# Convolution along the batch as Toeplitz block products, and the context's upper halves read in place from float32

**Profiler page.** One profiled execution on the slowest core, in us unless ns is written; L12 is line 12 of the kernel. 1 busy time (PEld: TensorE's weight loads), 2 busy tenths in 40 slices (PEclk: granted clock), 3 DMA queues, 4 the chain that ended last, 5 costly groups with the idle time before them and its releaser, 6 DMA issues. The chain is left out here.

```text
span 2596.7 us, 60962 instructions
## 1 busy us (share of the span) xinstructions
PE 2265.9 (87%) x24786; PEld 1731.6 (67%) x24786; DVE 1794.7 (69%) x3417; ACT 1187.5 (46%) x2108; POOL 1142.2 (44%) x951
## 2 busy tenths in 40 slices
PE   5988889998786969699898999999899899978997
PEld 4666677777443646477787777777777777755454
DVE  5898987777343558588787877878788788841434
ACT  5767767675112224354454454445445445420111
POOL 4333444331432223355455555545455445530563
PEclk9999999999897769899999999999999999988998
DMA  5535554552311000100000000000000000010441
GB/s 162 171 100 164 157 158 116 152 157 65 120 46 41 1 0 1 70 26 26 26 2 26 26 26 26 26 2 25 26 26 25 26 2 26 2 33 36 118 127 47
DMA packets 91223, 156.51 MB, mean 60 GB/s; under 512 B 14661, under 2 KB 70690, under 8 KB 90682
## 3 DMA queue, kind: packets, MB, share of 16 engines
q1 hardware_dynamic: 84794, 140.14, 17.6%
q0 software_dynamic: 6144, 12.30, 1.9%
HBM read 89.94 MB, written 25.58 MB: 44 GB/s over the span
## 5 line engine op out<-in xcount | busy, mean ns | idle before, releaser
L1803 POOL TENSOR_TENSOR gc_pl<-gc_s 128x896 bf16<-128x896 f32 x192 | 320.0, 1681 | 289.6 <-ACT gc_s L1992 289.6
L2061 DVE SCALAR_TENSOR_TENSOR gc_s<-ps,gc_rk,gc_mask 128x224 f32<-128x224 f32 x768 | 304.5, 444 | 122.3 <-PE ps L1867 105.1
L1792 POOL TENSOR_TENSOR gc_sql<-x_chan 128x512 bf16<-128x512 f32 (+1 forms) x192 | 196.1, 1021 | 298.6 <-ACT x_chan L1981 298.6
L1845 PE MATMUL ps<-gc_wh,gc_chl 128*128 128x128 bf16 x3072 | 285.8, 219 | 2.1 <-DVE gc_vb L2046 1.2
L1882 PE MATMUL ps<-gc_vb,gc_s 128*112 128x129 bf16 (+1 forms) x3072 | 283.9, 220 | 0.1
L1867 PE MATMUL ps<-qbuf,gc_kh 128*128 (+1 forms) x1536 | 247.7, 262 | 33.6 <-issue 21.9
L1981 ACT ACTIVATE x_chan<-ps,cols 128x512 f32<-128x512 f32 (+1 forms) x192 | 129.1, 672 | 322.4 <-PE ps L1833 322.4
L1882 PEld LDWEIGHTS ps<-gc_vb,gc_s 128*112 128x112 bf16 x3072 | 274.5, 130 | 0.5 <-POOL gc_pl L1803 0.2
L1882 PE MATMUL ps<-gc_vb,gc_pl 128*112 128x129 bf16 x1536 | 271.9, 219 | 0.0
L1845 PE MATMUL ps<-gc_wl,gc_chl 128*128 128x128 bf16 x1536 | 267.0, 219 | 0.0
L408 POOL TENSOR_TENSOR ll_cl<-ll_c,ll_ch 128x1000 bf16<-128x1000 f32 x48 | 107.6, 2241 | 352.6 <-ACT ll_ch L660 352.6
(11 more groups left out here) (250 smaller groups left out, 5783.8 us busy)
## 6 DMA issues: line engine op xcount, KB each, us to landing
ll_c<-in_ctx_t SPq DMA_DIRECT2D x48, 500.0 KB, 6.5
ll_kk<-ll_kh SPq DMA_DIRECT2D x384, 62.5 KB, 2.3
gc_chl<-ctx_split SPq DMA_DIRECT2D x32, 750.0 KB, 5.6
ll_kk<-ll_kl POOLq DMA_DIRECT2D x192, 62.5 KB, 2.3
ctx_split<-ll_ch SPq DMA_DIRECT2D x48, 250.0 KB, 6.1
ctx_split<-ll_cl SPq DMA_DIRECT2D x48, 250.0 KB, 6.2
e_wtb<-e_rows SPq DMA_DIRECT2D x24, 448.0 KB, 5.0
e_w<-in_w1b SPq DMA_DIRECT2D x8, 736.0 KB, 4.3
```

Of the source, the lines that this page charges most:

```text
L1792: pool.tensor_tensor(sql[:, group(g)], sq[:, group(g)], sqh[:, group(g)], ALU.subtract).then_inc(sq_ready, 1)
L1803: pool.tensor_tensor(pl[:, h, lo:hi, :], s[:, h, lo:hi, :], high_of(h, lo, hi, 0, QN), ALU.subtract).then_inc(p_ready, 1)
L1845: m = pe.matmul(ps[:, BANK[(g + 1) % 2], t % GT * GD:(t % GT + 1) * GD], chl[:, x, p1, c, t * P:(t + 1) * P], (wh, wl)[p2][:, 1, c, k * GD ...
L2061: m = v.scalar_tensor_tensor(s[:, k % 2, t, :].rearrange("p (a q) -> p a q", q=S), ps[:, SC_BANK[j % 2], o:o + QN].rearrange("p (a q) -> p ...
```

**Old kernel.**

| what | value |
|---|---|
| time, median of 3 runs | 2598.25 us (2595.37 to 2600.16) |
| profiled execution: its own time, its span | 2598.46 us, 2596.7 us |
| PE, DVE, ACT, POOL busy | 87%, 69%, 46%, 44% |
| mean granted clock of PE, share of full speed | 0.949 |
| bytes moved by DMA | 156.51 MB |

**Reference program.**

```python
# block 1: gated long convolution along the batch axis (l = 16), per channel
up = einsum('lbd,ed->lbe', layernorm(x), W_in) + b_in
x0, x1, v = split(short_conv3(up), 3)           # depthwise, three taps
v = v * x1
y = irfft(rfft(v, 2*l) * rfft(k, 2*l), 2*l)[..., :l] + v * conv_bias
x = norm(x + (y * x0) @ W_out)
# block 2: linear attention over the context, 16 heads, 64 features each
k1 = relu(heads(ctx @ Wk.T + bk) @ Wkf.T) * mask;  vv = heads(ctx @ Wv.T + bv)
q1 = relu(heads(x @ Wq.T + bq) @ Wqf.T)
out = (q1 @ (k1.T @ vv)) / (q1 @ sum(k1) + 1e-8);  x = norm(x + out @ Wo.T + bo)
# block 3: experts; block 4: self-attention
# block 5: grouped attention over the same context, its own Wk, Wv
# block 6: experts
```

**Modification.** The 62 multiply-adds go. The gated input `v` is stored to DRAM and loaded so that 16 tokens of 8 channels fill the partitions; 32 float32 products with block-diagonal Toeplitz matrices (8 channels of 16 x 16, made on the host) form the convolution in slots 42, 43, 46 and 47; ACT copies the results out, and they return through DRAM to the channel layout, where DVE adds the bias term. Gate, output and query steps start earlier, and the query steps of a tile are 15 slots apart, not 9. `ch` and `wh` go: the high half is read in place as the upper 16 bits of float32 (`upper`, in use elsewhere in the kernel before), with the context double-buffered in float32. Only the low half is stored; `grouped_context` loads the float32 context and the low half. At the start DVE makes the low half of the weights, POOL's clears come later, and ACT issues four of the key copies. `qf`, `qt`, `at`, `oc` move into `uc`, which is free by then.

```diff
-    TAP = SHORT + 3 * len(ORDER)
-    GATE = TAP + 2 * (2 * B - 1)
-    OUT = GATE + 2
+    CONV = (42, 43, 46, 47)
+    GATE = 55
+    OUT = GATE + 4
     TURN = OUT + NT + 3
-    QUERY, PERIOD = TURN + NT, 9
+    QUERY, PERIOD = TURN + NT + 1, 15
+    GROUP = P // B
...
-        c32 = sb("c32", [P, KD, NS], F32)
-        ch = sb("ch", [P, KD, NS], BF16)
+        c32 = sb("c32", [P, 2, KD, NS], F32)
...
-        wh = sb("wh", [P, 2 * KD * D], BF16)
...
+        def context(part, i, k, at):
+            return cl[:, k, at] if part else upper(c32[:, i % 2, k, at])
...
-                sp.dma_start(c32[:, :, group(g)], dram["ctx_t"][i, :, :, group(g)]).then_inc(c_loaded[g], 16)
+                sp.dma_start(c32[:, i % 2, :, group(g)], dram["ctx_t"][i, :, :, group(g)]).then_inc(c_loaded[g][i % 2], 16)
...
+            def keep(i, g):
+                sp.dma_start(dram["ctx_low"][i, :, :, group(g)], cl[:, :, group(g)]).then_inc(kept[g], 16)
...
+            def toeplitz(j):
+                sp.dma_start(toep[:, j % 2, :, :], dram["toep"][:, j * GROUP:(j + 1) * GROUP, :]).then_inc(t_loaded[j % 2], 16)
+            def store_conv_input():
+                sp.wait_ge(conv_v_ready, 2)
+                for a in range(2):
+                    sp.dma_start(dram["conv_v"][(1 - a) * P:(2 - a) * P, :], uc[:, 1 + a, :]).then_inc(v_stored, 16)
+            def load_conv_input():
+                sp.wait_ge(v_stored, 32)
+                sp.wait_ge(short_done, len(ORDER))
+                tokens = dram["conv_v"].rearrange("(g c) (b s) -> (c b) g s", c=GROUP, s=SP)
+                for j in range(4):
+                    sp.dma_start(vt[:, j, :].rearrange("p (g s) -> p g s", s=SP),
+                                 tokens[:, j * GROUP:(j + 1) * GROUP, :]).then_inc(v_loaded, 16)
+            def store_conv_output():
+                sp.wait_ge(conv_copied, 4)
+                tokens = dram["conv_y"].rearrange("(g c) (b s) -> (c b) g s", c=GROUP, s=SP)
+                for j in range(4):
+                    sp.dma_start(tokens[:, j * GROUP:(j + 1) * GROUP, :],
+                                 yt[:, j, :].rearrange("p (g s) -> p g s", s=SP)).then_inc(y_stored, 16)
+            def load_conv_output():
+                sp.wait_ge(y_stored, 64)
+                sp.dma_start(y[:, :, :], dram["conv_y"].rearrange("(k p) n -> p k n", p=P)).then_inc(y_loaded, 16)
+            high_keys(0, 0, (0,))
...
                 for g in range(NG):
+                    if i + 1 < B:
+                        if i:
+                            sp.wait_ge(v_ps, NTT + (i - 1) * NTT + (g + 1) * GT)
+                        load(i + 1, g)
                     sp.wait_ge(c_ready, i * NG + g + 1)
-                    if i + 1 < B:
-                        load(i + 1, g)
                     keep(i, g)
+                if i == 3:
+                    load_conv_input()
+                if i == 4:
+                    load_conv_output()
                 high_keys(i, 2)
                 if i + 1 < B:
                     high_keys(i + 1, 0)
+                    if i == 3:
+                        for j in range(2):
+                            sp.wait_ge(conv_ps, j + 1)
+                            toeplitz(2 + j)
                     high_keys(i + 1, 1)
...
+                if i == 2:
+                    store_conv_input()
+                if i == 3:
+                    store_conv_output()
...
-                pool.wait_ge(c_hi, i * NG + g + 1)
+                pool.wait_ge(c_loaded[g][i % 2], 16 * (i // 2 + 1))
                 if i:
-                    pool.wait_ge(kept[g], 32 * i)
-                pool.tensor_tensor(cl[:, :, group(g)], c32[:, :, group(g)], ch[:, :, group(g)],
-                                   ALU.subtract).then_inc(c_ready, 1)
+                    pool.wait_ge(kept[g], 16 * i)
+                    pool.wait_ge(v_ps, NTT + (i - 1) * NTT + (g + 1) * GT)
+                whole = c32[:, i % 2, :, group(g)]
+                high = c32[:, i % 2, :, :].bitcast(BF16).rearrange("p k (n w) -> p k n w", w=2)[:, :, group(g), 1]
+                pool.tensor_tensor(cl[:, :, group(g)], whole, high, ALU.subtract).then_inc(c_ready, 1)
...
+                if s in CONV:
+                    j = CONV.index(s)
+                    pe.wait_ge(t_loaded[j % 2], 16 * (j // 2 + 1))
+                    if j:
+                        pe.wait_ge(conv_copied, j)
+                    else:
+                        pe.wait_ge(up_ready, 2 * len(ORDER))
+                        pe.wait_ge(v_loaded, 64)
+                    for n in range(GROUP):
+                        at = slice(n * SP, (n + 1) * SP)
+                        m = pe.matmul(ps[:, T_BANK, at], toep[:, j % 2, n, :], vt[:, j, at], start=True, stop=True)
+                    m.then_inc(conv_ps, 1)
...
-            def context(i, g):
-
-                act.wait_ge(c_loaded[g], 16 * (i + 1))
-                if i:
-                    act.wait_ge(kept[g], 32 * i)
-                act.activation(ch[:, :, group(g)], c32[:, :, group(g)], ACT.Copy).then_inc(c_hi, 1)
...
+                if s in CONV:
+                    j = CONV.index(s)
+                    act.wait_ge(conv_ps, j + 1)
+                    act.activation(yt[:, j, :], ps[:, T_BANK, :], ACT.Copy).then_inc(conv_copied, 1)
...
-            act.wait_ge(w_loaded, 96)
-            act.activation(wh[:, :], w32[:, :], ACT.Copy).then_inc(w_own, 1)
-            context(0, 0)
-            act.activation(mh[:, :, :], mask[:, :, :], ACT.Copy).then_inc(w_own, 1)
+            act.wait_ge(f_loaded, 64)
             act.activation(wf[:, :], wf32[:, :], ACT.Copy).then_inc(wf_hi, 1)
+            act.activation(mh[:, :, :], mask[:, :, :], ACT.Copy).then_inc(m_hi, 1)
             act.wait_ge(small_loaded, 16)
-            context(0, 1)
             for c in range(2):
                 keys(0, 0, c)
-            context(0, 2)
+            act.wait_ge(kt_hi, 2)
+            for pair in range(4):
+                act.dma_start(kk[PC:2 * PC, 0, pair, :, :], kh[pair * PC:(pair + 1) * PC, 0, :, :]).then_inc(kk_ready[0], 16)
             for c in range(2):
...
-                if t % GT == GT - 1 and i + 1 < B:
-                    context(i + 1, t // GT)
...
-                if s in (TAP, TAP + len(taps)):
-                    k = 1 if s == TAP else 0
-                    own.settle()
-                    own.mark(v.tensor_scalar(y[:, k, :], uc[:, 2 - k, :], env.col("conv_bias", k), None, ALU.mult))
-                if TAP <= s < GATE:
-                    n, x = divmod(s - TAP, len(taps))
-                    k, x = 1 - n, taps[x]
-                    lo, hi = max(x, 0), min(B + x, B)
-                    own.settle()
-                    own.mark(v.scalar_tensor_tensor(shifted(y[:, k, :], 0, lo, hi), shifted(uc[:, 2 - k, :], x, lo, hi),
-                                                    env.col("filt", k * TAPS + x % TAPS), shifted(y[:, k, :], 0, lo, hi),
-                                                    ALU.mult, ALU.add))
                 if GATE <= s < GATE + KD:
                     k = s - GATE
+                    v.wait_ge(y_loaded, 16)
+                    own.mark(v.scalar_tensor_tensor(y[:, k, :], uc[:, 2 - k, :], env.col("conv_bias", k), y[:, k, :],
+                                                    ALU.mult, ALU.add))
...
+            v.tensor_tensor(wl[:, :], w32[:, :], upper(w32[:, :]), ALU.subtract).then_inc(w_ready, 1)
...
-        chl = env.sb(ctx, "gc_chl", [P, 2, 2, KD, NP], BF16)
+        cf = env.sb(ctx, "gc_cf", [P, 2, KD, NP], F32)
+        cl = env.sb(ctx, "gc_cl", [P, 2, KD, NP], BF16)
...
+        def context(part, x, c, at):
+            return cl[:, x, c, at] if part else upper(cf[:, x, c, at])
...
-                for part in range(2):
-                    sp.dma_start(chl[:, x, part, :, 0:NS], dram["ctx_split"][b, :, part, :, :]).then_inc(c_loaded[x], 16)
+                sp.dma_start(cf[:, x, :, 0:NS], dram["ctx_t"][b]).then_inc(c_loaded[x], 16)
+                sp.dma_start(cl[:, x, :, 0:NS], dram["ctx_low"][b]).then_inc(c_loaded[x], 16)
...
-                                  chl[:, x, p2, c, group(g)], start=(n == 0), stop=(n == 5))
+                                  context(p2, x, c, group(g)), start=(n == 0), stop=(n == 5))
...
+def _toeplitz(k):
+    import numpy as np
+    at = np.arange(B)
+    out = np.zeros((P // B, B, D * B // P, P // B, B), np.float32)
+    for c in range(P // B):
+        taps = k[c::P // B][:, (at[None, :] - at[:, None]) % (2 * B)]
+        out[c, :, :, c, :] = taps.transpose(1, 0, 2)
+    return out.reshape(P, D * B // P, P)
```

More of the change, by code:

```diff
@@ L32 @@
 for _name, _n in (("gamma", 2), ("beta", 2), ("b_in", 6), ("short_w", 18), ("short_b", 6), ("conv_bias", 2),
-                  ("filt", 64), ("bq0", 2), ("bk0", 2), ("bq1", 16), ("bk1", 4), ("bv1", 4), ("qn", 1), ("kn", 1)):
+                  ("bq0", 2), ("bk0", 2), ("bq1", 16), ("bk1", 4), ("bv1", 4), ("qn", 1), ("kn", 1)):
     COLS[_name] = _at
@@ L253, in linear_layers @@
```

(99 more changed lines are left out.)

9 lines of the change are left out of this document (1 added, 8 removed).

**Effect.** New time over old: 1.0041, so close to no change.

The change took 2607.09 us (median of 6 runs, 2604.28 to 2608.88) against 2596.26 us before: slower, ratio 1.0041, 95% interval 1.0028 to 1.0054. The profiled execution took 2605.55 us.

A forecast was written before the change was run, and what follows sets the result against it. VectorE was taken to bound the first stage's slots that carry a convolution tap. Gains of 25 + 8 + 5 less costs of 5 and 4 make 29 us, giving 2569 us, range 2548 to 2590 us.

The forecast's parts named there:

- Taking 62 multiply-adds (44.5 us) off VectorE gives 25 us: First stage, slots with convolution taps: without them a slot takes 2.45 us, so some 25 of VectorE's 44.5 us come off.
- The context copy that leaves ScalarE gives 8 us: First stage, chain from TensorE through ScalarE to VectorE: 48 copies, 49.3 us, mostly hidden; dropping them gains 8 us.
- The start comes 5 us sooner: Start of first stage: without the copies, feature products, which began at 29.3 us, come some 5 us earlier.
- The convolution on TensorE costs 5 us: First stage: 32 added float32 products at 0.25 us each with loads, 8 us, of which 5 us show.
- Products that read the upper half in place cost at most 4 us: Both context stages: about 1,100 wide products on the view, 367 ns against 359 ns, cost at most 4 us.
- The way to slower: Convolution's DRAM trip fills the in-order queue; key copies come late in three batches, context stages lose: 2610 us; slower 0.07.

**Why the prediction was wrong.**

Forecast were 29 us less, 2569 us; measured was a change from 2596.3 to 2607.1 us, 11 us more. Two steps of the forecast failed. It took VectorE, with the 62 multiply-adds of the convolution, for what holds a slot, and priced their removal at 25 us; left out of the kernel before, they were worth 6 us. And it put the move of the gate, output and query steps to earlier slots, 15 instead of 9 slots a query tile, at nothing, without a reason; it cost 12 us, and it is the main cause of the slowdown.

With the whole change in place but these steps in their slots of before, the kernel took 2598.39 us against 2598.47 us for the one before (ratio 0.9996, the change 1.0041); the move thus costs 0.45%, some 12 us, which is all of the loss. Most of it hangs on a single slot: with the query steps one slot earlier and all else as in the change the kernel took 2598.34 us against 2597.12 us (ratio 1.0005). In the change the attend step of two batches (the 16 small float32 products of a query tile with the running state) fell in slot 2, right behind a standstill of TensorE of 1.9 us in slot 1, and TensorE ran at half clock (1.2 GHz) for 7 and 10 us there; one slot earlier the step fills the standstill, the clock stays whole at these two places, and they take 10 us less. Filling two standstills of 1.9 us is worth at most 4 us of these 10 by an estimate; what is left goes with the slower clock, though no run changes the clock alone.

How the attend step lengthens the fall is not shown. The clock falls about a microsecond after TensorE starts again and before the step begins, and a fall behind this standstill is nothing new: the standstill stands in slot 1 of most batches, and half clock followed five of ten of them in the change and two of eight in the kernel before, for 3 to 4 us where no attend step stood behind it. With the step behind it the falls lasted 7 and 10 us in the change, and again with the convolution left out and with its input's trip left out. In all, TensorE was at half clock for some 24 us from 50 to 640 us before, 38 us in the change, and 24 us with the query steps one slot earlier. Why the clock falls behind some of the standstills and not behind others is open.

The Trainium skill (TensorE: Matmul & The Clock Gate, part 1 on the HAM clock gate) says that the gate follows how busy TensorE has been of late, and that the ratio takes two values only, half and full. The rows agree on the two values: windows inside the fall show 0.50, those outside 1.00. On what makes it fall they say less, since standstills of equal length were followed by either.

The steps of the forecast, one by one:

- *Taking 62 multiply-adds (44.5 us) off VectorE gives 25 us.* Mis-sized, and the largest error. With the multiply-adds left out of the kernel before and nothing in their place, it took 2592.78 us against 2598.47 us, 6 us. VectorE was busy for 93% of that stretch (167.6 of 180 us from 160 to 340 us), but TensorE, through ScalarE and VectorE's other work, stood right behind it: slots 48 to 96 took 2.96 us each with the multiply-adds and 2.91 us each without, not the 2.45 us that was assumed. The forecast compared eight slots at 2.5 us with twenty at 3.0 us and put the difference down to the length of the taps; but the eight left out slots 0 and 1 of a batch, which take 2.9 and 4.3 us even without taps, and the twenty held them twice. In the changed kernel the multiply-adds weigh more, for a reason that is not shown: with all steps in their old slots, slots 48 to 184 took 429.9 us with them and 419.8 us with the new convolution, some 10 us.
- *The context copy that leaves ScalarE gives 8 us.* Wrong. With the multiply-adds and the old slots put back, so that of the change only the context part was left, the stage took 593.9 us from slot 12 on, 593.2 us before. The copy had been hidden.
- *The start comes 5 us sooner.* Right in kind, too small: the feature products began 7.4 us sooner in the change, and slot 12 began 8.9 us sooner with the context part alone. But the third stage gives 3.9 us back, which the forecast didn't count, since its first context load is half as large again. The context part alone took 2595.55 us against 2598.47 us (ratio 0.9991, 0.9980 to 1.0002).
- *The convolution on TensorE costs 5 us.* Mis-sized. With it left out of the change the kernel took 2595.56 us (ratio 0.9986 against 1.0041), so it costs 14 us: a wait of 3.9 us for its input with half the clock behind it, another of 1.8 us for the second pair of matrices, and four blocks of 1.9 us or more, between which TensorE's in-order work and the copies on ScalarE stand in line. Without the input's trip through DRAM the kernel took 2602.05 us (ratio 1.0020), 5 to 6 us less. The 0.25 us that was counted for a product came out near (236 ns at full clock) by luck: it was taken from the 225 ns of a record of half the columns, but a product there is two records that overlap, and 16 of them took 1.85 us, 116 ns each. What failed is that the sum put the waits at nothing.
- *Products that read the upper half in place cost at most 4 us.* The size per product was right: 393 to 397 ns against 384 ns for a compact operand, and 386 to 390 ns for the compact high half before. The sum was not: 1,100 products at the 8 ns that were read make 9 us, and no reason was given for less than half of it. No loss of time from it is seen; the third stage took 1244 us from its first products to its last score subtraction, 1246 us before. The Trainium skill (SBUF — State Buffer, the note on cachelines under Door 1) says how far one can stride for free by the type, for bfloat16 8 elements; the view strides by 2. The measured 2 to 3% stand against "free", but they are near it.
- *The way to slower, that the trip fills the one queue, delays the key copies in three batches and brings 2610 us.* Not what happened, and that this time lies near the measured one is luck. TensorE waited 3.5 us in all for key copies in the first stage, 2.65 us of it at the start; the trip hurt at one place, where TensorE waited for the input. How much of that wait is the queue's order is not shown (the four loads of the input were issued from 154.0 to 162.8 us, behind six transfers of the context).

By ratios, the context part gives 0.09%, trading the taps for the new convolution in the old slots costs 0.05%, the move of the steps 0.45%; together 0.41%, each with an uncertainty of 0.15 to 0.2%. That they add up is no proof, since each is the step from one measured kernel to the next. Against the forecast 40 us are missing, roughly so: 15 us of the multiply-adds (10 us in the changed kernel for 25), 8 us of the copy, 9 us of the convolution, 12 us of the move, less the 4 us for products that didn't show.

**What to carry to other kernels.**

Relieving an engine that is busy for 93% of a stretch isn't worth the busy time taken off it (44.5 us here, for 6 us): count what the next engine needs over a whole period of the pattern, the slow slots included, before pricing the gain; leaving the work out in one run prices it outright. When a change also moves steps to other slots of an in-order schedule, price the move as a change of its own, and look at where each step falls in the period: work that fills a wait of TensorE was nearly free there, and one slot later it cost 9 us here.

**What the runs showed of the hardware that was not expected.**

- TensorE's granted clock fell from full to half (2.4 to 1.2 GHz) about 1 us after a standstill of 1.9 us in a stream that was otherwise dense, and stayed there for 7 us and, in another batch, 10 us; an attend step of 16 small float32 products, 1.85 us at full clock, took 3.23 us in it. Standstills of the same length in other batches were followed by 3 to 4 us of half clock or by none.
- Eight float32 products of 128 x 128 by 64 columns took 1.89 us at full clock, 236 ns each, in two records each; the mean length of a record, 300 ns over all four blocks, is not the price of a product.
- 4.5 MB of context instead of 3.0 MB ahead of a 6 KB transfer in the same queue delayed the small one's user by 3.9 us.
